# A six-stage transformer layer: the last product's low parts move from GpSimd to VectorE, its stores to the sync queue, and every loop gets a branch-prefetch hint

## The chip, the cores and the metric

One core of a Trainium2 chip runs the program. It has TensorE (PE, matrix products), VectorE (DVE), ScalarE (ACT), GpSimd (POOL) and SyncE (SP), which here only issues DMAs. The metric is the device time of one execution in microseconds (us), the median over several runs.

## What is computed

A layer with cross attention and a quantised feed-forward block on x of 8 x 1024 x 512. Shortened to its core:

```
x = x + attention(layernorm(x), ctx, ctx, causal)              # 16 heads of 32
x_q = round(layernorm(x) * s1) / s1                            # 16-bit grid
hidden = gelu(x_q @ W_in_int8 + b_in)                          # 512 -> 2048
s = 32767 / max|hidden|
h_q = clip(round(hidden * s), -32768, 32767) / s
out = x + h_q @ W_out_int8 + b_out                             # 2048 -> 512
```

The last two lines are the stage that the change rewrites.

## The kernel before, in words

Six functions run one after another, each with its own semaphores and a block that all engines leave together: project_queries, project_context, attend, merge, expand and contract. Every engine has its own instruction list and its own loop (`Fori`); the order of an engine's work is the order in which the code writes it, and engines meet only at semaphores. The loops run over chunks of 512 tokens (`CH`), 16 in all (`NCH`), two chunks to an iteration; attend has 16 turns with 15 of them in its loop, merge 4.

**contract** (lines 1349 to 1496 of the profile) computes the last two lines above. A chunk's hidden values lie in DRAM as 16 blocks of 128 x 512; four of them (`HP`) make a piece of 128 x 2048, and a chunk has four pieces (`NP`). The on-chip buffer `h` holds eight pieces, that is two chunks.

- SP loads each piece (L1383; the wait on L1381 is for the low part of the piece that the slot held before) and the residual `x1` (L1391, after the sums `y` of two chunks earlier).
- DVE turns a piece into the quantised values (`integers`): scale and upper clip (L1441), lower clip and addition of the rounding constant (L1443), and four instructions of 512 columns that subtract the constant and multiply by a weight-scale ratio per block (L1446).
- ACT rounds the result to 16-bit floats, `hi` (L1468). POOL computes `lo`, the remainder `h - hi` (L1404), and adds the output bias to `x1`, four instructions to a chunk (L1411).
- PE multiplies `hi` and `lo` with the weights, 32 matmuls of 128 x 128 by 512 columns to a piece (L1493), into four accumulators of a chunk; two sets of four take turns.
- DVE scales the accumulators and adds `x1`: `y` (L1457), four instructions to a chunk. ACT's queue stores `y` (L1475), 1 MB to a chunk.

`hi` and `lo` have four slots, one for each piece of a chunk, so a piece's slot is free when PE has read the same piece of the chunk before (`s_mm`). In its loop DVE does the four pieces of chunk n + 1 and then the `y` of chunk n. The loop prepares one chunk beyond the last: n + 1 reaches 16, and chunk 0 is loaded and prepared again, 17 chunks in all. The output does not use it.

## Time and profile before

| | us |
|---|---|
| median of 3 runs | 4151.69 (4151.02 to 4153.42) |
| the profiled execution, its own time | 4151.6 |
| its span, first to last instruction | 4149.7 |
| PE busy over the span | 3647.3 (88%) |
| DVE busy | 2902.4 (70%) |
| POOL busy | 2143.9 (52%) |
| ACT busy | 1991.8 (48%) |
| mean granted TensorE clock | 0.93 |

How to read it: times are from one profiled execution and counted from the span's start. Busy time is time in which an engine had an instruction in execution, and an instruction that is held up while it runs counts as busy for all of it. An engine's shares are averages over six stages with different limits, so each stage is read by itself. "Idle before" is the time between two instructions of an engine, with the engine or the DMA that ended it.
### The profile page before, as it was taken

The page shows a single profiled execution, that of the slowest core. Times are in us where ns is not written, and L with a number is a line of the kernel's source. Part 1 is how long each engine was busy: PE and PEld are TensorE (multiplying, and loading weights), DVE is VectorE, ACT ScalarE, POOL GpSimd, SP SyncE. Part 2 cuts the span into 40 slices and gives each one's busy share as a digit, 9 for nine tenths or more (in the row PEclk, how much of TensorE's full clock was granted, in tenths as well). Part 3 has the DMA queues.
Part 4 walks back from the last instruction along what each step waited for, and adds up shares of the span by engine and source line. Part 5 has one row for each costly group of instructions (what it writes and reads, how often), then busy time and mean ns, then how long its engine had stood idle before and what let it go on. Part 6 is the DMA issues. An engine that isn't in the chain of part 4 may idle for free. (4 is left out here: it accounts for less than half of the span.)

```text
span 4149.7 us, 62975 instructions
## 1 busy us (share of the span) xinstructions
PE 3647.3 (88%) x19143; PEld 1336.8 (32%) x19143; DVE 2902.4 (70%) x4161; ACT 1991.8 (48%) x2238; POOL 2143.9 (52%) x1454
## 2 busy tenths in 40 slices
PE   5979995989899998999999999988879997887785
PEld 3434441222222222222222222224434443333332
DVE  6766665767676676666767676647754445999999
ACT  4542222656556565655656565555645554222222
POOL 0000002767677676767767676777631111666666
PEclk8999996999999999999999999999989998988887
DMA  5754543121211212122121212218844445434442
GB/s 195 240 178 165 173 156 96 37 66 47 66 51 57 62 46 71 45 62 62 47 62 49 69 50 59 61 41 287 283 187 188 197 192 212 180 146 179 182 169 94
DMA packets 211454, 498.83 MB, mean 120 GB/s; under 512 B 25924, under 2 KB 84036, under 8 KB 184004
## 3 DMA queue, kind: packets, MB, share of 16 engines
q1 hardware_dynamic: 179048, 396.46, 29.1%
q10 hardware_dynamic: 32256, 100.67, 6.3%
q8 instruction: 58, 0.95, 0.1%
q14 instruction: 92, 0.75, 0.1%
HBM read 261.63 MB, written 184.55 MB: 108 GB/s over the span
## 5 line engine op out<-in xcount | busy, mean ns | idle before, releaser
L735 DVE TENSOR_REDUCE p_half_max<-p_scores 128x1 f32<-128x512 f32 x2040 | 1313.0, 686 | 600.1 <-PE p_scores L873 562.5
L687 POOL TENSOR_TENSOR p_pair_sum<-p_probT 128x512 f32<-128x512 f32 x1024 | 1289.3, 1272 | 616.1 <-ACT p_probT L841 603.9
L841 ACT ACTIVATE p_probT<-p_scoresT 128x1024 f32<-128x1024 f32 x1024 | 1033.6, 1025 | 800.0 <-PE p_scoresT L891 400.1
L891 PE MATMUL p_scoresT<-p_qs,p_ks 106*128 106x512 f16 x2048 | 678.1, 399 | 140.0 <-DMA p_qs<-p_lo 118.7
L873 PE MATMUL p_scores<-p_ks,p_qs 96*128 96x512 f16 x2048 | 704.9, 397 | 46.2 <-DMA p_qs<-p_lo 27.4
L900 PE MATMUL p_acc<-p_probT,p_v 128*32 128x512 f32 x4112 | 570.4, 628 | 0.2 <-ACT p_probT L841 0.2
L1404 POOL TENSOR_TENSOR p_lo<-p_h,p_hi 128x2048 f16<-128x2048 f32 x68 | 291.2, 4282 | 233.7 <-ACT p_hi L1468 233.7
L1340 PE MATMUL p_acc<-p_hi,all_win 128*128 128x512 f16 x1024 | 388.9, 380 | 12.0 <-POOL p_lo L1245 12.0
L1493 PE MATMUL p_acc<-all_wout,p_hi 128*128 128x512 f16 x1024 | 289.2, 409 | 115.9 <-POOL p_lo L1404 115.9
L1340 PE MATMUL p_acc<-p_lo,all_win 128*128 128x512 f16 x1024 | 388.9, 380 | 0.0
L891 PEld LDWEIGHTS p_scoresT<-p_qs,p_ks 106*128 106x128 f16 x2048 | 182.0, 100 | 632.7 <-ACT p_probT L841 330.3
L873 PEld LDWEIGHTS p_scores<-p_ks,p_qs 96*128 96x128 f16 x2048 | 194.3, 99 | 572.1 <-DVE p_half_max L735 357.4
L1468 ACT ACTIVATE p_hi<-p_h 128x2048 f16<-128x2048 f32 x68 | 130.0, 1911 | 510.0 <-DVE p_h L1446 510.0
L1446 DVE TENSOR_SCALAR p_h<-p_h,p_rel 128x512 f32<-128x512 f32 x272 | 348.2, 1339 | 2.4
L1291 DVE TENSOR_REDUCE p_high<-p_g 128x1 f32<-128x2048 f32 x64 | 146.3, 2286 | 245.3 <-ACT p_g L1322 245.3
L1493 PE MATMUL p_acc<-all_wout,p_lo 128*128 128x512 f16 x1024 | 281.4, 400 | 0.0
L1322 ACT ACTIVATE p_g<-p_acc,p_b_in,p_alpha 128x512 f32<-128x512 f32 x256 | 193.8, 777 | 172.7 <-PE p_acc L1340 172.6
L906 PE MATMUL p_acc_sum<-p_pair_sum,p_ones 128*32 128x512 f32 x2056 | 273.8, 605 | 0.8 <-POOL p_pair_sum L687 0.8
L1245 POOL TENSOR_TENSOR p_lo<-p_raw,p_hi 128x2048 f16<-128x2048 f32 x17 | 69.3, 4076 | 382.1 <-ACT p_hi L1307 382.1
L894 PE MATMUL p_scoresT<-p_tri,p_diag 128*128 128x128 f16 x1024 | 227.3, 222 | 0.0
L318 PE MATMUL p_acc<-p_hi,qkv_w_hi 128*128 128x512 f16 x512 | 194.6, 380 | 0.0
L318 PE MATMUL p_acc<-p_lo,qkv_w_hi 128*128 128x512 f16 x512 | 194.6, 380 | 0.0
(186 smaller groups left out, 4269.9 us busy)
## 6 DMA issues: line engine op xcount, KB each, us to landing
p_h<-h_s SPq DMA_DIRECT2D x68, 1024.0 KB, 12.0
h_s<-p_g SPq DMA_DIRECT2D x64, 1024.0 KB, 3.9
p_x<-x SPq DMA_DIRECT2D x35, 1024.0 KB, 7.8
p_ctx<-ctxT SPq DMA_DIRECT2D x33, 1024.0 KB, 5.3
p_oT<-oT_s SPq DMA_DIRECT2D x36, 512.0 KB, 4.5
p_raw<-xnT_s SPq DMA_DIRECT2D x17, 1024.0 KB, 6.5
p_raw<-kT_s SPq DMA_DIRECT2D x33, 512.0 KB, 4.3
p_raw<-qT_s SPq DMA_DIRECT2D x33, 512.0 KB, 5.2
```

The lines of the kernel that those rows point to most:

```text
L318: last = pe.matmul(bank, stationary(a, k), moving(b, k), start=(k == 0 and n == 0), stop=(k == KD - 1 and n == 2))
L687: pool.tensor_tensor(pair_sum[:, p % 2, j, :], probT[:, p % 2, j, 0, :], probT[:, p % 2, j, 1, :], ALU.add).then_inc(s_pre, 1)
L735: dve.tensor_reduce(half_max[:, slot, h * 4 + n // 2, n % 2:n % 2 + 1], scores[:, bank_of(t, p, n), :], axis=AX.X, op=ALU.max, negate=True ...
L841: act.activation(probT[:, p % 2, j, :, :], scoresT[:, j % 2, :, :], ACT.Exp).then_inc(s_exp, 1)
L873: pe.matmul(scores[:, bank, :], qs[par][0:QK, half, h, qt * P:(qt + 1) * P], ks[par][0:QK, h, kh * CH:(kh + 1) * CH], start=True, stop=Tru ...
L891: last = pe.matmul(bank, ks[par][:, j, kt * P:(kt + 1) * P], qs[par][:, half, j, :], start=True, stop=not diagonal)
L900: last = pe.matmul(acc[j * HD:(j + 1) * HD, :], v[par][:, 2 * p + k, j * HD:(j + 1) * HD], probT[:, p % 2, j, k, :], start=(p == 0 and k = ...
L906: last = pe.matmul(acc_sum[j * HD:(j + 1) * HD, :], ones[:, 0:HD], pair_sum[:, p % 2, j, :], start=(p == 0), stop=(p == 3))
L1340: last = pe.matmul(acc[:, o % 8, :], win16[:, k, f * P:(f + 1) * P], part[:, c, k, :], start=(k == 0 and part is hi), stop=(k == KD - 1 an ...
L1404: pool.tensor_tensor(lo[:, p, :, :], h[:, c * NP + p, :, :], hi[:, p, :, :], ALU.subtract).then_inc(s_lo, 1)
L1446: dve.tensor_scalar(h[:, slot, f, :], h[:, slot, f, :], ROUND, rel[:, p * HP + f:p * HP + f + 1], ALU.subtract, ALU.mult).then_inc(s_int, 1)
L1493: last = pe.matmul(acc[:, c * 4 + t, :], part[:, p, f, t * P:(t + 1) * P], wout16[:, p * HP + f, :], start=(p == 0 and f == 0 and part is hi),
```

## The change

- ACT does scale and rounding in one instruction, `h * scale + ROUND` (`rounded`, now L1501). DVE clips in the rounded domain, one instruction (now L1462), and then one instruction of 2048 columns subtracts the constant and multiplies by the ratio, which is a broadcast tensor now (L1464).
- `lo` is computed by DVE (L1471); POOL keeps the bias.
- The order on DVE and ACT is skewed by a piece: clip and scale of piece p, then the low part of piece p - 1; on ACT rounding of piece p, then `hi` of piece p - 1.
- The surplus chunk is gone: the last turn stands outside the loop on SP, DVE and ACT.
- SP issues the stores, after the loads of a turn; the last chunk is stored tile by tile, 256 KB each.
- PE takes the last piece of each chunk tile by tile: the eight matmuls of one accumulator, then the next accumulator. `s_mm` counts seven steps to a chunk (three pieces, four tiles), and DVE waits for each tile before its `y`.

```diff
+def loop(eng, start, end):
...
+    return eng.bass.Fori(start, end, engines=[eng.engine], hint_back_edge=True)
...
-            with sync.Fori(0, NCH // 2) as i:
+            with loop(sync, 0, NCH // 2) as i:
...
+        SCALED = 7
+        STEPS = NP - 1 + CT
+        def pieces_read(n, p):
+            return n * STEPS + (p + 1 if p < NP - 1 else STEPS)
...
-            load(0, 0)
-            with sync.Fori(0, NCH // 2) as i:
+            def store(n, count, rows):
+                sync.wait_ge(s_y, count)
+                sync.sem_inc(s_mark, 1)
+                sync.dma_start(out[bass.ds(n * CH + rows.start * P, (rows.stop - rows.start) * P), :].rearrange("(t p) d -> p t d", p=P),
+                               y[:, rows, :]).then_inc(s_ys, 16)
+            def turn(i, first, last):
                 for c in range(2):
                     n = i * 2 + c
                     sync.wait_ge(s_y, n * CT + CT)
                     sync.sem_inc(s_mark, 1)
                     sync.dma_start(x1[:, c, :, :], x1_s[bass.ds(n * P, P), :, :]).then_inc(s_x[c], 16)
-                    load(n + 1, 1 - c)
+                    if not (last and c == 1):
+                        load(n + 1, 1 - c)
+                    if not (first and c == 0):
+                        store(n - 1, n * CT + 2 * CT, slice(0, CT))
+            sync.sem_inc(s_ys, 16)
+            load(0, 0)
+            turn(0, True, False)
+            with loop(sync, 1, NCH // 2 - 1) as i:
+                turn(i, False, False)
+            turn(NCH // 2 - 1, False, True)
+            for t in range(CT):
+                store(NCH - 1, (NCH + 1) * CT + t + 1, slice(t, t + 1))
+            sync.wait_ge(s_ys, (NCH + CT) * 16)
...
-            def low_parts(n, c):
-                for p in range(NP):
-                    pool.wait_ge(s_hi, n * NP + p + 1)
-                    pool.wait_ge(s_mm, n * NP + p + 1)
-                    pool.tensor_tensor(lo[:, p, :, :], h[:, c * NP + p, :, :], hi[:, p, :, :], ALU.subtract).then_inc(s_lo, 1)
-            low_parts(0, 0)
-            with pool.Fori(0, NCH // 2) as i:
+            pool.memset(ones[:, :], 1.0).then_inc(s_c, 1)
+            pool.wait_ge(s_c, 2 * 16 + 2)
+            with loop(pool, 0, NCH // 2) as i:
                 for c in range(2):
                     pool.wait_ge(s_x[c], i * 16 + 16)
                     for t in range(CT):
                         pool.tensor_tensor(x1[:, c, t, :], x1[:, c, t, :], bias[:, :], ALU.add).then_inc(s_xb, 1)
-                    low_parts(i * 2 + (c + 1), 1 - c)
...
-            def integers(chunk, c, turn):
+            assert steps[0] == SCALED
+            def integers(chunk, c, p):
+                slot = c * NP + p
+                n = chunk * NP + p
+                v = h[:, slot, :, :]
+                dve.wait_ge(s_rnd, n + 1)
+                dve.tensor_scalar(v, v, ROUND - 32768.0, ROUND + 32767.0, ALU.max, ALU.min).then_inc(s_int, 1)
+                dve.wait_ge(s_int, n * 2 + 1)
+                dve.scalar_tensor_tensor(v, v, ROUND, rel[:, p * HP:(p + 1) * HP].unsqueeze(2).to_broadcast([P, HP, CH]),
+                                         ALU.subtract, ALU.mult).then_inc(s_int, 1)
+            def low_parts(chunk, c, p):
+                n = chunk * NP + p
+                dve.wait_ge(s_hi, n + 1)
+                dve.wait_ge(s_mm, pieces_read(chunk, p))
+                dve.tensor_tensor(lo[:, p, :, :], h[:, c * NP + p, :, :], hi[:, p, :, :], ALU.subtract).then_inc(s_lo, 1)
+            def pieces(chunk, c):
                 for p in range(NP):
-                    slot = c * NP + p
-                    n = chunk * NP + p
-                    v = h[:, slot, :, :]
-                    dve.wait_ge(s_h[slot], turn * 16 + 16)
-                    dve.tensor_scalar(v, v, sc[:, 3:4], 32767.0, ALU.mult, ALU.min).then_inc(s_int, 1)
-                    dve.wait_ge(s_int, n * (2 + HP) + 1)
-                    dve.tensor_scalar(v, v, -32768.0, ROUND, ALU.max, ALU.add).then_inc(s_int, 1)
-                    dve.wait_ge(s_int, n * (2 + HP) + 2)
-                    for f in range(HP):
-                        dve.tensor_scalar(h[:, slot, f, :], h[:, slot, f, :], ROUND, rel[:, p * HP + f:p * HP + f + 1],
-                                          ALU.subtract, ALU.mult).then_inc(s_int, 1)
-            integers(0, 0, 0)
-            with dve.Fori(0, NCH // 2) as i:
+                    integers(chunk, c, p)
+                    if p > 0:
+                        low_parts(chunk, c, p - 1)
+                low_parts(chunk, c, NP - 1)
+            pieces(0, 0)
+            def turn(i, last):
                 for c in range(2):
-                    integers(i * 2 + (c + 1), 1 - c, i + c)
-                    dve.wait_ge(s_mm, (i * 2 + c) * NP + (NP + 4))
+                    if not (last and c == 1):
+                        pieces(i * 2 + (c + 1), 1 - c)
                     dve.wait_ge(s_xb, (i * 2 + c) * CT + CT)
                     dve.wait_ge(s_ys, (i * 2 + c) * 16 + 16)
                     for t in range(CT):
+                        dve.wait_ge(s_mm, (i * 2 + c) * STEPS + (STEPS + NP + t))
                         dve.scalar_tensor_tensor(y[:, t, :], acc[:, c * 4 + t, :], sc[:, 2:3], x1[:, c, t, :], ALU.mult, ALU.add).then_inc(s_y, 1)
+            with loop(dve, 0, NCH // 2 - 1) as i:
+                turn(i, False)
+            turn(NCH // 2 - 1, True)
...
-            def high_parts(chunk, c):
+            def rounded(chunk, c, p, turn):
+                slot = c * NP + p
+                act.wait_ge(s_h[slot], turn * 16 + 16)
+                act.activation(h[:, slot, :, :], h[:, slot, :, :], ACT.Identity, bias=offset[:, 0:1], scale=sc[:, 3:4]).then_inc(s_rnd, 1)
+            def high_parts(chunk, c, p):
+                n = chunk * NP + p
+                act.wait_ge(s_int, (n + 1) * 2)
+                act.wait_ge(s_mm, pieces_read(chunk, p))
+                act.activation(hi[:, p, :, :], h[:, c * NP + p, :, :], ACT.Copy).then_inc(s_hi, 1)
+            def pieces(chunk, c, turn):
                 for p in range(NP):
-                    n = chunk * NP + p
-                    act.wait_ge(s_int, (n + 1) * (2 + HP))
-                    act.wait_ge(s_mm, n + 1)
-                    act.activation(hi[:, p, :, :], h[:, c * NP + p, :, :], ACT.Copy).then_inc(s_hi, 1)
-            high_parts(0, 0)
-            with act.Fori(0, NCH // 2) as i:
+                    rounded(chunk, c, p, turn)
+                    if p > 0:
+                        high_parts(chunk, c, p - 1)
+                high_parts(chunk, c, NP - 1)
+            act.wait_ge(s_chain, SCALED)
+            pieces(0, 0, 0)
+            with loop(act, 0, NCH // 2 - 1) as i:
                 for c in range(2):
-                    high_parts(i * 2 + (c + 1), 1 - c)
-                    act.wait_ge(s_y, (i * 2 + c) * CT + (3 * CT))
-                    act.dma_start(out[bass.ds((i * 2 + c) * CH, CH), :].rearrange("(t p) d -> p t d", p=P), y[:, :, :]).then_inc(s_ys, 16)
-            act.wait_ge(s_ys, NCH * 16 + 16)
+                    pieces(i * 2 + (c + 1), 1 - c, i + c)
+            pieces(NCH - 1, 1, NCH // 2 - 1)
...
-                        for f in range(HP):
-                            for part in (hi, lo):
-                                for t in range(CT):
-                                    last = pe.matmul(acc[:, c * 4 + t, :], part[:, p, f, t * P:(t + 1) * P], wout16[:, p * HP + f, :],
-                                                     start=(p == 0 and f == 0 and part is hi),
-                                                     stop=(p == NP - 1 and f == HP - 1 and part is lo))
-                        last.then_inc(s_mm, 1)
+                        if p < NP - 1:
+                            for f in range(HP):
+                                for part in (hi, lo):
+                                    for t in range(CT):
+                                        last = product(c, p, f, part, t)
+                            last.then_inc(s_mm, 1)
+                        else:
+                            for t in range(CT):
+                                for f in range(HP):
+                                    for part in (hi, lo):
+                                        last = product(c, p, f, part, t)
+                                last.then_inc(s_mm, 1)
```

DVE in contract, one piece at the top of the loop, before (`p_h` is the piece in place, `p_rel` the ratios; ISA and REGISTER_ALU are waits and register arithmetic):

```order
L1450 UNCONDITIONAL_BRANCH
L1450 ISA
L1441 TENSOR_SCALAR p_h<-p_h,p_sc 128x2048
L1442 ISA
L1443 TENSOR_SCALAR p_h<-p_h 128x2048
L1444 REGISTER_ALU
L1446 TENSOR_SCALAR p_h<-p_h,p_rel 128x512 x4
```

and now, the first piece, the second, and the low part of the first (`p_lo`):

```order
L1492 UNCONDITIONAL_BRANCH
L1492 BRANCH_PREFETCH_HINT
L1492 ISA
L1462 TENSOR_SCALAR p_h<-p_h 128x2048
L1463 ISA
L1464 SCALAR_TENSOR_TENSOR p_h<-p_h,p_rel 128x2048
L1461 REGISTER_ALU
L1462 TENSOR_SCALAR p_h<-p_h 128x2048
L1463 ISA
L1464 SCALAR_TENSOR_TENSOR p_h<-p_h,p_rel 128x2048
L1470 ISA
L1471 TENSOR_TENSOR p_lo<-p_h,p_hi 128x2048
```

Six instructions of a piece became three: one with a constant operand and two that read two tensors; the low part stands a piece behind.

POOL in contract, the end of its code before (`p_x` is `x1`):

```order
L1407 UNCONDITIONAL_BRANCH
L1407 ISA
L1411 TENSOR_TENSOR p_x<-p_x,p_b_out 128x512 x4
L1402 ISA
L1404 TENSOR_TENSOR p_lo<-p_h,p_hi 128x2048
L1402 REGISTER_ALU
L1404 TENSOR_TENSOR p_lo<-p_h,p_hi 128x2048
L1402 REGISTER_ALU
L1404 TENSOR_TENSOR p_lo<-p_h,p_hi 128x2048
L1402 REGISTER_ALU
L1404 TENSOR_TENSOR p_lo<-p_h,p_hi 128x2048
L1411 TENSOR_TENSOR p_x<-p_x,p_b_out 128x512 x4
```

and now:

```order
L1423 UNCONDITIONAL_BRANCH
L1425 MEMSET p_ones 2x128
L1427 UNCONDITIONAL_BRANCH
L1427 BRANCH_PREFETCH_HINT
L1427 ISA
L1431 TENSOR_TENSOR p_x<-p_x,p_b_out 128x512 x8
L1427 REGISTER_ALU
L1427 COMPARE_AND_BRANCH
L1355 UNCONDITIONAL_BRANCH
```

The bias is all that is left on POOL, and it no longer stands behind the low parts of the chunk before.

SP at the end of a loop iteration, before (`p_h` is a load of a piece; the stores of `y` stood on ACT's queue, L1475):

```order
L1381 REGISTER_ALU
L1383 ISA
L1383 DMA p_h<-h_s 128x2048
L1386 REGISTER_ALU
L1386 COMPARE_AND_BRANCH
```

and now:

```order
L1394 ISA
L1394 DMA p_h<-h_s 128x2048
L1397 REGISTER_ALU
L1399 ISA
L1399 DMA out<-p_y 128x4x512
L1416 REGISTER_ALU
L1416 COMPARE_AND_BRANCH
```

The store of the chunk before stands behind the four loads of a turn and ahead of the next `x1`.

## Rows read from the trace of the kernel before

**Rows 1.** Busy time of the engines in two stretches: expand, contract.

```profile
core 0: us, PE busy (x) PEld busy (x) DVE busy (x) ACT busy (x) POOL busy (x), PEclk, DMA share, GB/s
3059.80:3503.30 443.50, 443.49 (x2048) 200.64 (x2048) 203.54 (x118) 231.06 (x278) 65.23 (x16) 1.00 0.47 185
3515.60:4149.70 634.10, 488.42 (x2048) 209.41 (x2048) 624.26 (x472) 129.95 (x68) 405.33 (x132) 0.85 0.41 163
```

**Rows 2.** Groups of contract: busy us, mean ns, then idle before and who ended it.

```profile
L1446 DVE TENSOR_SCALAR p_h<-p_h,p_rel 128x512 f32<-128x512 f32 x272 | 348.2, 1339 | 2.4
L1404 POOL TENSOR_TENSOR p_lo<-p_h,p_hi 128x2048 f16<-128x2048 f32 x68 | 291.2, 4282 | 233.7 <-ACT p_hi L1468 233.7
L1468 ACT ACTIVATE p_hi<-p_h 128x2048 f16<-128x2048 f32 x68 | 130.0, 1911 | 510.0 <-DVE p_h L1446 510.0
```

**Rows 3.** Timeline of DVE, one chunk of contract: start us, us.

```profile
3656.70 4.61 DVE L1441 TENSOR_SCALAR p_h<-p_h,p_sc 128x2048 f32<-128x2048 f32 x1
...
3668.08 1.27 DVE L1441 TENSOR_SCALAR p_h<-p_h,p_sc 128x2048 f32<-128x2048 f32 x1
3669.39 1.23 DVE L1443 TENSOR_SCALAR p_h<-p_h 128x2048 f32<-128x2048 f32 x1
3670.65 5.34 DVE L1446 TENSOR_SCALAR p_h<-p_h,p_rel 128x512 f32<-128x512 f32 x4
3675.91 1.27 DVE L1441 TENSOR_SCALAR p_h<-p_h,p_sc 128x2048 f32<-128x2048 f32 x1
...
3691.61 2.71 DVE L1457 SCALAR_TENSOR_TENSOR p_y<-p_acc,p_sc,p_x 128x512 f32<-128x512 f32 x4
3694.25 4.62 DVE L1441 TENSOR_SCALAR p_h<-p_h,p_sc 128x2048 f32<-128x2048 f32 x1
```

**Rows 4.** Timeline of POOL and PE in that chunk.

```profile
3660.19 7.28 POOL L1411 TENSOR_TENSOR p_x<-p_x,p_b_out 128x512 f32<-128x512 f32 x4
3670.18 4.35 POOL L1404 TENSOR_TENSOR p_lo<-p_h,p_hi 128x2048 f16<-128x2048 f32 x1 [2.70 <-ACT p_hi L1468]
...
3674.58 1.89 PE L1493 MATMUL p_acc<-all_wout,p_hi 128*128 128x512 f16 x4 [6.96 <-POOL p_lo L1404]
```

**Rows 5.** Groups elsewhere: instructions like the new ones of DVE and ACT.

```profile
L415 DVE SCALAR_TENSOR_TENSOR p_lo<-p_ctx,p_sc,p_hi 128x2048 f16<-128x2048 f32 x17 | 39.8, 2343 | 3.4 <-ACT p_hi L467 3.4
L1275 DVE TENSOR_SCALAR p_raw<-p_raw 128x2048 f32<-128x2048 f32 x17 | 20.9, 1227 | 0.6
L467 ACT ACTIVATE p_hi<-p_ctx,p_sc 128x2048 f16<-128x2048 f32 x17 | 33.9, 1994 | 14.9 <-DMA p_ctx<-ctxT 14.9
```

**Rows 6.** Single lines, ns min/median/max: DVE with POOL busy, POOL idle; a bias add.

```profile
L1109 DVE SCALAR_TENSOR_TENSOR p_shift<-p_mv,p_rstd x64: 159/447/1175, 2811.7 to 3035.9; 128x1 f32<-128x1 f32 x64
L182 DVE SCALAR_TENSOR_TENSOR p_shift<-p_mv,p_rstd x18: 161/162/164, 11.3 to 261.1; 128x4 f32<-128x4 f32 x18
L1065 POOL TENSOR_TENSOR p_x<-p_x,p_bo x68: 1257/1272/1287, 2803.9 to 3033.4; 128x512 f32<-128x512 f32 x68
```

**Rows 7.** Timeline: contract on DVE and ACT, first instruction, last sums, last store.

```profile
3515.75 1.28 DVE L1441 TENSOR_SCALAR p_h<-p_h,p_sc 128x2048 f32<-128x2048 f32 x1 [0.82 <-DMA p_h<-h_s]
...
4142.05 2.71 DVE L1457 SCALAR_TENSOR_TENSOR p_y<-p_acc,p_sc,p_x 128x512 f32<-128x512 f32 x4
...
4144.93 0.38 ACTq L1475 DMA_DIRECT2D out<-p_y  x1
```

**Rows 8.** DMAs: KB each, median us from issue to landing.

```profile
p_h<-h_s SPq DMA_DIRECT2D x68, 1024.0 KB, 12.0
p_b_out<-b_out SPq DMA_DIRECT2D x1, 256.0 KB, 2.7
```

**Rows 9.** PE's closing branch in attend, and waits: us in total, times, longest.

```profile
L982 PEldq COMPARE_BRANCH  x15: 76/215/3862, 830.8 to 2670.3; - x15
...
PE p_scoresT L891 <- DMA p_qs<-p_lo: 118.7, 29, 5.0
PE p_scoresT L891 <- issue: 16.2, 14, 3.8
```

More of the change, by code:

```diff
@@ L213, in _ @@
             low_weights(3)
-            with dve.Fori(0, NCH // 2) as i:
+            with loop(dve, 0, NCH // 2) as i:
                 for c in range(2):
@@ L266, in _ @@
             high_weights(3)
-            with act.Fori(0, NCH // 2) as i:
+            with loop(act, 0, NCH // 2) as i:
                 for c in range(2):
@@ L301, in _ @@
             pe.wait_ge(s_parts, 1)
-            with pe.Fori(0, NCH // 2) as i:
+            with loop(pe, 0, NCH // 2) as i:
                 for c in range(2):
@@ L385, in _ @@
             load(0, 0)
-            with sync.Fori(0, NCH // 2) as i:
+            with loop(sync, 0, NCH // 2) as i:
                 for c in range(2):
@@ L429, in _ @@
             low_part(0, 0)
-            with dve.Fori(0, NCH // 2) as i:
+            with loop(dve, 0, NCH // 2) as i:
                 for c in range(2):
@@ L470, in _ @@
             high_part(0, 0)
-            with act.Fori(0, NCH // 2) as i:
+            with loop(act, 0, NCH // 2) as i:
                 for c in range(2):
@@ L496, in _ @@
             pe.wait_ge(s_chain, 1)
-            with pe.Fori(0, NCH // 2) as i:
+            with loop(pe, 0, NCH // 2) as i:
                 for c in range(2):
@@ L647, in _ @@
             turn(0, True, False)
-            with sync.Fori(1, TURNS - 1) as i:
+            with loop(sync, 1, TURNS - 1) as i:
                 turn(i, False, False)
@@ L698, in turn @@
                                                    ALU.mult).then_inc(s_out, 1)
-            with pool.Fori(0, TURNS - 1) as i:
+            with loop(pool, 0, TURNS - 1) as i:
                 turn(i, False)
@@ L795, in turn @@
                                 normaliser(blk, (n - 3) // 2)
-            with dve.Fori(0, TURNS - 1) as i:
+            with loop(dve, 0, TURNS - 1) as i:
                 turn(i, False)
@@ L853, in turn @@
                                 split(n, p // 2, p % 2)
-            with act.Fori(0, TURNS - 1) as i:
+            with loop(act, 0, TURNS - 1) as i:
                 turn(i, False)
@@ L980, in turn @@
                         max_tile(7)
-            with pe.Fori(0, TURNS - 1) as i:
+            with loop(pe, 0, TURNS - 1) as i:
                 turn(i, False)
@@ L1045, in _ @@
             load_oT(1, 1)
-            with sync.Fori(0, TURNS) as i:
+            with loop(sync, 0, TURNS) as i:
                 for q in range(CPT):
@@ L1071, in _ @@
                 add_bias(t, 0)
-            with pool.Fori(0, TURNS) as i:
+            with loop(pool, 0, TURNS) as i:
                 for t in range(NT):
@@ L1091, in magnitude @@
                 dve.tensor_reduce(high[:, t:t + 1], xn[:, t, :], axis=AX.X, op=ALU.max, apply_absolute_value=True).then_inc(s_high, 1)
-            with dve.Fori(0, TURNS) as i:
+            with loop(dve, 0, TURNS) as i:
                 for t in range(NT):
@@ L1140, in _ @@
             act.wait_ge(s_eps, 1)
-            with act.Fori(0, TURNS) as i:
+            with loop(act, 0, TURNS) as i:
                 for t in range(NT):
@@ L1173, in transposes @@
                 last.then_inc(s_tr, 1)
-            with pe.Fori(0, TURNS) as i:
+            with loop(pe, 0, TURNS) as i:
                 for t in range(NT):
@@ L1224, in _ @@
             load(0, 0)
-            with sync.Fori(0, NCH // 2) as i:
+            with loop(sync, 0, NCH // 2) as i:
                 load(i * 2 + 1, 1)
@@ L1280, in _ @@
             integers(0, 0)
-            with dve.Fori(0, NCH // 2) as i:
+            with loop(dve, 0, NCH // 2) as i:
                 for p in range(NP):
@@ L1310, in _ @@
             act.wait_ge(s_scale, 2)
-            with act.Fori(0, NCH // 2) as i:
+            with loop(act, 0, NCH // 2) as i:
                 for o in range(2 * FT):
@@ L1331, in _ @@
             pe.wait_ge(s_chain, 1)
-            with pe.Fori(0, NCH // 2) as i:
+            with loop(pe, 0, NCH // 2) as i:
                 for o in range(2 * FT):
@@ L1449, in _ @@
-            integers(0, 0, 0)
-            with dve.Fori(0, NCH // 2) as i:
+            assert steps[0] == SCALED
[8 more added lines that the diff above has]
+                                         ALU.subtract, ALU.mult).then_inc(s_int, 1)
@@ L1470, in _ @@
-            high_parts(0, 0)
-            with act.Fori(0, NCH // 2) as i:
+            def rounded(chunk, c, p, turn):
[7 more added lines that the diff above has]
+                act.activation(hi[:, p, :, :], h[:, c * NP + p, :, :], ACT.Copy).then_inc(s_hi, 1)
@@ L1483, in _, with product @@
             spread_max(pe, "pe", both[:, :], 2, tops, acc[:, 0, :], ident, ones, s_pe0, s_top)
             pe.wait_ge(s_chain, 2)
-            with pe.Fori(0, NCH // 2) as i:
+            def product(c, p, f, part, t):
+                return pe.matmul(acc[:, c * 4 + t, :], part[:, p, f, t * P:(t + 1) * P], wout16[:, p * HP + f, :],
+                                 start=(p == 0 and f == 0 and part is hi), stop=(p == NP - 1 and f == HP - 1 and part is lo))
+            with loop(pe, 0, NCH // 2) as i:
```

23 lines of the change are left out of this document (9 added, 14 removed).

## The prediction, made before the changed kernel was run

> **What bounds the kernel now.** The change touches two things: the loops of all six stages, by one instruction each, and the last stage, contract, by nearly everything. So I first took the busy time by stretch and looked for what a stage is limited by. In expand PE is busy for 443.49 of 443.50 us with 2048 matmuls, 0.2165 us each at full clock (2.4 GHz). Contract issues the same 2048 matmuls and takes 634.1 us; there DVE is busy 624.26 us, PE 488 [rows 1]. So PE could do a chunk in 128 x 0.2165 = 27.7 us, and DVE sets the pace.
>
> Second view, the groups of contract: what is DVE busy with? Its 512-column instruction (L1446) takes 1339 ns on average although one of 2048 columns takes 1227 elsewhere [rows 2, 5]. Third view, the timeline. A chunk goes from 3656.70 to 3694.25, 37.55 us [rows 3]: a first piece of 11.38 us, three of 7.84 (3668.08 to 3675.91 is one), 2.64 us for the four sums y. In the undisturbed piece two instructions take 2.57 us with their gaps and the four of L1446 take 5.34. POOL's low part starts at 3670.18 and lasts 4.35 us [rows 4]; DVE issues L1446 at 3670.65 and is done 1.5 us after POOL is. So DVE stands still while POOL works: the two share something, and a piece is the sum of both. The first piece is longer by 11.38 - 7.84 = 3.54 us because POOL also adds the bias four times in it (7.28 us in the record, interleaved with DVE). ACT and PE wait: ACT was idle 510 us for DVE [rows 2], PE 6.96 us in this chunk for POOL's low part, after which four matmuls took 1.89 us [rows 4] and the mean granted clock is 0.85 [rows 1]. DVE plus POOL is the bound, and the rest has slack.
>
> **The change, part by part.** The sum is made on the profiled execution, 4151.6 us with a span of 4149.7; the median is 4151.69, so no correction is needed. Contract runs from DVE's first instruction, 3515.75 [rows 7], to the end: 634.0 us.
>
> *A piece.* Removed: one scale (1.27), one clip (1.23), four L1446, and POOL's 4.35. Added on DVE: one clip with two constants, for which L1275 gives 1.23; one scalar_tensor_tensor of 2048 columns in 32 bits and one tensor_tensor of 2048. No tensor_tensor of that size runs on DVE before. The nearest row is L415, two tensors in, 2048 columns: 2.34 [rows 5]. Below it lies the one-tensor 1.23, which would need both tensors read at that rate, and nothing indicates it; I take 2.34 for both. With three gaps of 0.03 a piece costs 6.0 us instead of 7.84.
>
> *The adds of the bias.* POOL keeps four a chunk. Do they still hold DVE up, now that two of its three instructions are of another kind? Line L1109, 128 x 1 with two on-chip tensors, ran between 159 and 1175 ns, median 447, in the stage where POOL is busy; its like L182 took 161 to 164 with POOL idle, and one add takes 1.27 [rows 6]. So two-tensor instructions are held up as well. Price: the 3.54 us a chunk that the adds cost before; bounds 4 x (447 - 162) ns = 1.1 and 4 x 1.27 = 5.1. By the Trainium skill ("SBUF — State Buffer", section "Who interferes with whom") a DVE instruction with two on-chip inputs is blocked for the whole of a GpSimd instruction that reads there. Taken literally that is the upper bound, and the sum below would be 16 x 1.5 = 25 us longer; the measured 3.54 decides.
>
> *A chunk* in the steady state is then 4 x 6.0 + 2.64 + 3.54 = 30.2 us against PE's 27.7. DVE stays the bound.
>
> *ACT* gets a rounding per piece, for which L467 (scale from a tensor) gives 1.99, beside 1.91 for hi: 15.6 us a chunk in 30.2, on an engine that idled. Its new wait order (rounding of p, hi of p - 1) holds DVE only if hi comes late: after a clip and scale DVE does 6 us of other work, the next scale and a low part, while ACT needs 1.91 + 1.99. At a chunk's end the last low part needs hi of the last piece, 1.91 us, under 2.34 of the low part before. Nothing is exposed but the very first rounding, 2.0 us.
>
> *SP.* The store of y is behind its loads, six DMAs of 1 MB from one queue in a burst each chunk (before, five and one from ACT's). SP now waits for y(n - 1) ahead of the store, and the next x1 and loads are queued behind it; but x1 waited for the same y before, and the loads' low parts are older. Loads land 12.0 us after issue in the burst of before [rows 8], one more MB is some 4 us, and ACT asks for the first of them a chunk less a rounding after the burst, 28 us. Covered.
>
> *PE's tile order.* Eight matmuls into one bank are expand's pattern, 0.2165 us. No cost; at the end the first three tiles' sums and stores hide under PE.
>
> *The surplus chunk.* Before, DVE prepared a 17th chunk ahead of the last y (272 / 4 = 68 pieces [rows 2]). Now the last y waits for PE alone.
>
> *The hint.* One instruction at 51 tops of iterations on PE (8, 8, 15, 4, 8 and 8 in the six stages). PE's closing branch took 215 ns in the median [rows 9] and PE in expand had no gap from it [rows 1]; a hint of a tenth of a microsecond hides under PE's queued work. In attend some branches took up to 3.86 us; all waits of this kind sum to 16.2 us in 14 [rows 9], that is 13.2 over the median. But PE waits 118.7 us in 29 places of the same stage for loads of its operands, about 4.1 each, two a turn: a branch that returns sooner only waits longer there. I take zero.
>
> *Sum for contract.* First rounding 2.1; 64 pieces x 6.0 = 384.0; 14 sums y ahead of the last low part, x 2.64 = 37.0; adds 16 x 3.54 = 56.6: the last low part is done after 479.7 us. PE began this chunk when its first low part was there, 14.4 us earlier (two pieces without low part 7.3, three low parts 7.1), and needs 27.7: 13.3 more. Last sum 0.8, store of 256 KB 2.7 by the bias load of that size [rows 8] (at most 4.8, what the whole 1 MB took to the end before [rows 7]), ending 0.5. Total 497.0 against 634.0: 137 us gone. **4151.6 - 137 = 4015 us.** Of it 103 are 14 periods of 37.55 made 30.2; 28 lie behind the last but one y; 6 at the start.
>
> **Rivals.**
>
> 1. *The adds don't hold two-tensor instructions.* Then only clips are delayed, one or two a chunk at 3.54 / 4 each: 26.6 + 1.3 = 27.9, next to PE's 27.7. Contract takes 497.0 - 16 x 2.24 = 461 us, the kernel **3979**. For it: the y, which read PSUM and one on-chip tensor, are 2.71 in both rows [rows 3, 7], so not every DVE instruction is held. Against it: L1109 [rows 6].
> 2. *The hint pays.* If the slow branches in attend were on the path, 13 us come off on top: **4002**. Against it: the operand waits [rows 9]. By the Trainium skill ("Runtime: NRT & Kernel Launch", section "Instruction fetch mechanics") a taken branch to code outside the fetched window waits for a fetch. The median of 215 ns shows that this rarely happened here.
> 3. *The hint stalls its engine.* If marking the branch starts a fetch that the engine waits for, at the 3.86 us of the slowest branch [rows 9], and on SP too, so that attend's waits for loads don't absorb it: 51 x 3.86 = 197 us lost against 137 won, **4212, slower than before**. It decides from 137 / 51 = 2.7 us a top. Nothing before shows a hint; for it speaks only that a fetch has that price, against it that most branches find their code present.
> 4. *The hint does nothing at all.* That is in my sum already.
>
> A lowered PE clock is no rival: PE will be idle some 2.5 us a chunk, and even if the clock fell as at 3674.58, where four matmuls took 1.89 us in place of 0.87, the loss comes out of that idle time as long as DVE is the bound.
>
> **How the numbers follow.** Forecast 0.84, rival 1 0.09, rival 2 0.04, rival 3 0.03. Around the forecast, the bounds of the add give -39 to +25 us; 0.05 us more or less on each of 128 two-tensor instructions gives 6; a hint of 0.2 us exposed at all 51 tops gives 10. Range 3979 to 4048: it takes in rivals 1 and 2 and the upper bound of the adds with some of the rest. A measurement of this kernel can tell 0.2%, 8 us, from no change. Faster by more: the forecast and rivals 1 and 2, 0.97. Rival 3 is slower for a stall above (137 + 8) / 51 = 2.8 us (0.02); between 2.5 and 2.8 it lands within 0.2% (0.01).
>
> **What would show it.** In contract: the two 2048-column instructions at 2.34 us, most of them, and four a chunk at 3.2 to 3.6; DVE busy nearly all the time, first-to-first piece distance between chunks 30.2 us; POOL's adds at 1.3 to 3.6 us in the record; PE idle once a chunk for 2 to 3 us, ended by DVE's low part. In attend the same length and the operand waits grown by what branches lose. Wrong would be: DVE waiting for ACT or for loads, chunks of 28 us (rival 1), gaps of microseconds at the tops of iterations (rival 3), or two-tensor instructions that take other than 2.3 us undisturbed.

## The result, and the profile after

| | before | after |
|---|---|---|
| median, us | 4151.62 (4 runs, 4151.02 to 4153.42) | 4011.58 (4 runs, 4009.17 to 4012.36) |
| ratio, 95% interval | | 0.9661 [0.9644, 0.9678] |
| profiled execution, its own time, us | 4151.6 | 4010.84 |
| its span, us | 4149.7 | 4007.9 |
| contract, first work on a piece to the end, us | 634.0 | 484.4 |
| mean granted TensorE clock | 0.93 | 0.954 |

The kernel is faster by 140 us; 137 were forecast, and the range held. The rows that answer to those of before follow. First the busy time by stretch, expand and contract (columns as in [rows 1]).

```profile
3066.20:3509.70 443.50, 442.91 (x2047) 200.05 (x2045) 203.53 (x118) 231.48 (x279) 65.27 (x16) 1.00 0.47 185
3523.50:4007.90 484.40, 446.69 (x2048) 198.28 (x2048) 470.38 (x256) 247.73 (x128) 173.91 (x64) 0.98 0.52 203
```

DVE is still busy nearly all of contract (470 of 484 us), PE 447. POOL's 405 us of [rows 1] have become 174, and the granted clock is 0.98: after the first 16 us of contract it stayed at 1.0, and no pause of PE lowered it.

The groups of the instructions that are new or have changed their kind (columns as in [rows 2]):

```profile
L1431 POOL TENSOR_TENSOR p_x<-p_x,p_b_out 128x512 f32<-128x512 f32 x64 | 173.9, 2747 | 296.1 <-DMA p_x<-x_s 296.1
L1471 DVE TENSOR_TENSOR p_lo<-p_h,p_hi 128x2048 f16<-128x2048 f32 x64 | 164.7, 2589 | 0.0
L1464 DVE SCALAR_TENSOR_TENSOR p_h<-p_h,p_rel 128x2048 f32<-128x2048 f32 x64 | 161.9, 2529 | 2.2
L1501 ACT ACTIVATE p_h<-p_h,p_offset,p_sc 128x2048 f32<-128x2048 f32 x64 | 131.6, 2080 | 13.6 <-DVE p_sc L1453 13.6
L1462 DVE TENSOR_SCALAR p_h<-p_h 128x2048 f32<-128x2048 f32 x64 | 110.3, 1723 | 2.2 <-ACT p_h L1501 2.2
```

The means mix instructions that POOL held up with undisturbed ones, so the timeline of DVE is needed, one chunk of contract (it answers to [rows 3]), and POOL's in the same chunk (to [rows 4]):

```profile
3700.09 1.22 DVE L1462 TENSOR_SCALAR p_h<-p_h 128x2048 f32<-128x2048 f32 x1
...
3704.80 2.29 DVE L1464 SCALAR_TENSOR_TENSOR p_h<-p_h,p_rel 128x2048 f32<-128x2048 f32 x1
3707.01 2.29 DVE L1471 TENSOR_TENSOR p_lo<-p_h,p_hi 128x2048 f16<-128x2048 f32 x1
3709.21 2.30 DVE L1462 TENSOR_SCALAR p_h<-p_h 128x2048 f32<-128x2048 f32 x1
3711.55 3.24 DVE L1464 SCALAR_TENSOR_TENSOR p_h<-p_h,p_rel 128x2048 f32<-128x2048 f32 x1
3714.71 3.36 DVE L1471 TENSOR_TENSOR p_lo<-p_h,p_hi 128x2048 f16<-128x2048 f32 x1
3717.99 2.28 DVE L1462 TENSOR_SCALAR p_h<-p_h 128x2048 f32<-128x2048 f32 x1
...
3726.95 2.72 DVE L1490 SCALAR_TENSOR_TENSOR p_y<-p_acc,p_sc,p_x 128x512 f32<-128x512 f32 x4
3729.59 1.22 DVE L1462 TENSOR_SCALAR p_h<-p_h 128x2048 f32<-128x2048 f32 x1
```

```profile
3708.24 10.96 POOL L1431 TENSOR_TENSOR p_x<-p_x,p_b_out 128x512 f32<-128x512 f32 x4 [18.55 <-DMA p_x<-x_s]
```

A chunk takes 3729.59 - 3700.09 = 29.50 us. Undisturbed, the clip takes 1.22 us and the two-tensor instructions 2.29 each, 2.21 from one start to the next (3707.01 to 3709.21): a piece is 1.25 + 2.21 + 2.21 = 5.67 us, and a chunk without disturbance 4 x 5.67 + 2.64 = 25.32. While POOL adds the bias, four instructions in a row, two clips and two with two tensors, are longer by 1.08, 0.95, 1.07 and 1.06 us, one for each add. The adds thus cost 29.50 - 25.32 = 4.18 us a chunk.

The start of contract and its end, from timelines of ACT, DVE and PE (they answer to [rows 7] and the PE row of [rows 4]):

```profile
3523.48 4.08 ACT L1501 ACTIVATE p_h<-p_h,p_offset,p_sc 128x2048 f32<-128x2048 f32 x2 [13.55 <-DVE p_sc L1453]
...
3983.72 1.04 PE L1531 MATMUL p_acc<-all_wout,p_hi 128*128 128x512 f16 x4 [1.69 <-DVE p_lo L1471]
...
3988.11 4.49 DVE L1471 TENSOR_TENSOR p_lo<-p_h,p_hi 128x2048 f16<-128x2048 f32 x2
...
3999.78 0.75 DVE L1490 SCALAR_TENSOR_TENSOR p_y<-p_acc,p_sc,p_x 128x512 f32<-128x512 f32 x1 [4.54 <-DMA out<-p_y]
...
4004.65 0.75 DVE L1490 SCALAR_TENSOR_TENSOR p_y<-p_acc,p_sc,p_x 128x512 f32<-128x512 f32 x1 [0.98 <-PE p_acc L1531]
```

PE waits once a chunk for DVE's low part, 1.69 us in the chunk shown. The last low part is done at 3992.6, 469.1 us after the first rounding; the rest takes 15.3.

For the hint, PE's lines in two kernels follow: after, and the same kernel with the hint switched off (the experiment `e2_no_hints` below). Each row gives ns min/median/max, then the first and last start. L352 is the barrier ahead of attend, L988 attend's closing branch, L524 the barrier behind attend, L1198 the one ahead of contract, L1525 PE's first instruction of contract, which waits for nothing.

```profile
L352 PEldq EVENT_SEMAPHORE  x1: 51/51/51, 639.3 to 639.3; - x1
L988 PEldq COMPARE_BRANCH  x15: 80/216/228, 833.5 to 2672.9; - x15
L524 PEldq EVENT_SEMAPHORE  x1: 51/51/51, 2798.0 to 2798.0; - x1
L1198 PEldq EVENT_SEMAPHORE  x1: 51/51/51, 3514.5 to 3514.5; - x1
L1525 PEldq EVENT_SEMAPHORE  x1: 51/51/51, 3520.4 to 3520.4; - x1
```

```profile
L352 PEldq EVENT_SEMAPHORE  x1: 51/51/51, 638.3 to 638.3; - x1
L988 PEldq COMPARE_BRANCH  x15: 83/4280/4894, 831.8 to 2669.6; - x15
L524 PEldq EVENT_SEMAPHORE  x1: 51/51/51, 2793.8 to 2793.8; - x1
L1198 PEldq EVENT_SEMAPHORE  x1: 51/51/51, 3509.5 to 3509.5; - x1
L1525 PEldq EVENT_SEMAPHORE  x1: 51/51/51, 3509.7 to 3509.7; - x1
```

And PE's waits in attend, of after and then of the kernel without hints (us in total, times, longest; before is in [rows 9]):

```profile
PE p_scoresT L897 <- DMA p_qs<-p_lo: 135.8, 30, 5.0
...
PE p_scoresT L897 <- issue: 4.3, 14, 0.3
```

```profile
PE p_scoresT L897 <- DMA p_qs<-p_lo: 90.8, 20, 5.0
PE p_scoresT L897 <- issue: 46.8, 14, 4.9
```

The hint does what it says: no closing branch of PE in attend is longer than 0.23 us, where before the longest took 3.86 [rows 9] and without the hint the median was 4.28. Yet attend is not shorter. A turn (14 from the first branch to the last) takes (2672.9 - 833.5) / 14 = 131.4 us with the hint and 131.3 without: what the branch gives back, the wait for the operands' DMA takes (90.8 us become 135.8). And at the entry of contract PE stands still for 5.9 us between barrier and first instruction, against 0.2.

### The profile page after: what moved, and what is told of

The parts are those of the page before. It is cut to its first block and busy times, and to the rows that moved or that the text cites. A ratio compares the mean times of both kernels' runs of the same rounds, so it can differ in the third digit from the quotient of the medians.

```text
span 4007.9 us, 62855 instructions
## 1 busy us (share of the span) xinstructions
PE 3598.6 (90%) x19143; PEld 1323.0 (33%) x19143; DVE 2751.7 (69%) x3946; ACT 2108.8 (53%) x2298; POOL 1911.1 (48%) x1386
## 5 line engine op out<-in xcount | busy, mean ns | idle before, releaser
L897 PE MATMUL p_scoresT<-p_qs,p_ks 106*128 106x512 f16 x2048 | 676.4, 399 | 148.8 <-DMA p_qs<-p_lo 135.8
L1431 POOL TENSOR_TENSOR p_x<-p_x,p_b_out 128x512 f32<-128x512 f32 x64 | 173.9, 2747 | 296.1 <-DMA p_x<-x_s 296.1
L1531 PE MATMUL p_acc<-all_wout,p_lo 128*128 128x512 f16 x1024 | 295.2, 380 | 0.0
L324 PE MATMUL p_acc<-p_hi,qkv_w_lo 128*128 128x512 f16 x512 | 194.2, 379 | 0.0
```

The costliest lines, as they stand in the source:

```text
L324: last = pe.matmul(bank, stationary(a, k), moving(b, k), start=(k == 0 and n == 0), stop=(k == KD - 1 and n == 2))
L897: last = pe.matmul(bank, ks[par][:, j, kt * P:(kt + 1) * P], qs[par][:, half, j, :], start=True, stop=not diagonal)
L1531: return pe.matmul(acc[:, c * 4 + t, :], part[:, p, f, t * P:(t + 1) * P], wout16[:, p * HP + f, :], start=(p == 0 and f == 0 and part is ...
```

## The experiments

Theory: DVE's undisturbed instructions plus what POOL's adds hold up set contract's pace; the low part's move is most of the gain; the hint's price lies outside contract's loop. The rivals are those of the prediction: adds that hold nothing, a hint that pays, a hint that costs nothing. The ten kernels ran in three sets, each beside runs of the kernel before on the same chip (medians 4150.79, 4152.37 and 4152.82 us); a ratio is to those of its own set. The changed kernel's own 4011.58 us are from the set of the result.

### What the hint costs

`e1_hints_only` is the kernel before with the hint in every loop; `e2_no_hints` is the changed kernel without:

```diff
-            with pe.Fori(0, NCH // 2) as i:
+            with loop(pe, 0, NCH // 2) as i:
...
-    return eng.bass.Fori(start, end, engines=[eng.engine], hint_back_edge=True)
+    return eng.bass.Fori(start, end, engines=[eng.engine], hint_back_edge=False)
```

> The kernel before with the hint on every loop and nothing else. The changed kernel's contract stage starts some 7 us later than before, and I have two theories for it. (a) The hint costs a little at each top of an iteration: 4 to 8 us over the program, so 4156 to 4160 us, ratio 1.001 to 1.002; in attend the closing branches all at 0.2 us and the turns no shorter. (b) It is variation between runs: 4150 to 4154 us, ratio within 0.001 of 1. If the hint paid through the slow branches of attend, it would be 4140 or less.

> The changed kernel with the hint off in every loop. (a) The hint costs: 4004 to 4008 us, 4 to 8 below the changed kernel's 4011.6. (b) It does nothing: 4010 to 4013. Contract's period stays at 29.5 us in both.

Measured: 4159.45 us, ratio 1.0021 [1.0012, 1.003], and 4001.28 us, 0.9636 [0.9622, 0.9649]. The hint alone costs 8.7 us on the kernel before and 10.3 on the changed one. The first is clear of noise within its own set. For the second the intervals of the two ratios overlap, but the runs don't: at most 4001.9 us without the hint, at least 4009.17 with it. My zero was wrong, and rival 2 (the hint pays 13 us) has the wrong sign.

Where? Two pairs of complements on the changed kernel: the hint on PE alone and on all engines but PE; the hint in attend's loops alone and in all other stages.

```diff
-    return eng.bass.Fori(start, end, engines=[eng.engine], hint_back_edge=True)
+    return eng.bass.Fori(start, end, engines=[eng.engine], hint_back_edge=eng is eng.bass.tensor)
...
-def loop(eng, start, end):
+def loop(eng, start, end, hint=False):
...
+    return eng.bass.Fori(start, end, engines=[eng.engine], hint_back_edge=hint)
...
-            with loop(pe, 0, TURNS - 1) as i:
+            with loop(pe, 0, TURNS - 1, True) as i:
```

> The changed kernel with the hint in PE's loops alone (six hints instead of one in every engine's loops). Theory A (each engine's hint delays that engine at the entry and top of its loops, and the critical path passes over several engines there, so the 10 us are spread): 4002 to 4007 us, a part of the way from 4001.3 (no hint) to 4011.6 (all). Rival B (PE's own hints cost it all, since PE is on the path in five of the six stages): 4010 to 4013 us. Rival C (PE's hints cost nothing): 4000 to 4002 us.

> The changed kernel with the hint in the loops of every engine but PE, the complement of the last. Theory A (spread over engines): 4004 to 4010 us, its excess over 4001.3 and that of the kernel with PE's hints alone together 8 to 12 us. Rival B (PE's own hints cost it all): 4000 to 4003 us. Rival C (the other engines' hints cost it all): 4010 to 4013 us.

> The changed kernel with the hint in attend's five loops alone, where the slow closing branches are. What is to be told apart is where the 10 us of the hints lie. Theory A (they lie in every stage, some 3 us of them in attend, which took 2158.7 us from barrier to barrier with hints and 2155.5 without): 4002 to 4005 us, PE's closing branches at 0.2 us, its first instruction of contract 0.1 us after the barrier. Rival B (attend's hints cost nothing and the 10 us lie in the other loops, at the entry of contract above all, where PE's first instruction came 5.85 us after the barrier): 4000 to 4002 us. Rival C (attend's hints gain, since the slow branches of up to 4.9 us go, and the others lose more than 10): 3985 to 3998 us.

> The complement: the hint in every loop but attend's. Theory A (some 7 of the 10 us): 4006 to 4009 us, with the gap of 5.3 to 5.9 us between the barrier and PE's first instruction of contract. Rival B (all 10 us): 4009 to 4013 us, with that gap. Rival C: over 4013 us.

| hint in | us | ratio [95%] | attend, barrier to barrier | contract: barrier to PE's first |
|---|---|---|---|---|
| no loop | 4001.28 | 0.9636 [0.9622, 0.9649] | 2155.5 | 0.2 |
| PE's loops | 4004.42 | 0.9646 [0.9633, 0.9659] | 2157.6 | 0.1 |
| all but PE's | 4004.18 | 0.9646 [0.9633, 0.966] | 2156.7 | 1.3 |
| attend | 4005.24 | 0.9646 [0.9633, 0.9659] | 2158.7 | 0.1 |
| all but attend | 4008.58 | 0.9652 [0.9639, 0.9666] | 2156.0 | 5.5 |
| all | 4011.58 | 0.9661 [0.9644, 0.9678] | 2158.7 | 5.9 |

All four lie between the ends, as theory A wants, and no part has the whole price. By stage the parts add up: attend 4.0, the rest 7.3, together 11.3 of 10.3. By engine the medians don't: 3.1 and 2.9, together 6.0, under the 8 to 12 that theory A wanted (and 4005.24 lies just above its 4005). But runs of one of these kernels lie up to 8.8 us apart, and the intervals overlap with their neighbours', so a part of 3 us is a point estimate, no more, and whether the engines' parts add up is not decided.

Two places can be read in the traces as well. Attend is 3.2 us longer when all its loops have the hint, although its branches are shorter; in the six kernels of this kind it takes 2158.6 to 2160.7 us, in the four without any hint there 2154.9 to 2156.4. And the standstill of PE ahead of contract appears only when PE and the other engines have hints in the other stages (5.3 us in `e1_hints_only` also). It delays PE's first product there by less than its length, because without it PE waited for the bias load until 3512.82, 3.1 us after its first instruction: some 2.7 us are lost.

In the profiled executions of after and of the kernel without hints contract's first work starts 7.7 us apart (3523.48 and 3515.74). By the lines above, 1.0 us of this lies ahead of attend, 3.2 in attend, 0.8 in merge and expand and 2.7 at the entry of contract. From there to the end both take 484.4 us, so contract's own loops lose nothing.

The profile also counts DMA packets of the kind "instruction" (queue, kind: packets, MB, share of the DMA engines). Those of queue 8 over the whole span, first after, then without hints, then before:

```profile
q8 instruction: 21, 0.34, 0.0%
...
q8 instruction: 121, 1.98, 0.2%
...
q8 instruction: 58, 0.95, 0.1%
```

Between the first and the last closing branch of attend, after has none of these packets, the kernel without hints 99, and the kernel before 36, all in the turns of its four slow branches. In all kept traces together PE closes attend's loop 180 times. Each of the 36 branches that take over 1 us (3.3 to 4.9) ends 1.3 to 1.8 us after the end of such a packet; none of the 144 short ones has one. Ahead of contract, each of the six kernels with the standstill (5.1 to 5.9 us) has one such packet in it, which ends 1.3 to 1.5 us before PE's first instruction (after: from 3518.02 for 0.93 us), and the six others have none. By these times PE waits for code in both places. The traces don't show why, with hints, the code behind the loop has not been fetched by then, nor what passes in the 2.6 to 3.5 us between the barrier and that packet.

### What POOL's adds cost

`e4_adds_twice` gives POOL four more adds a chunk, into a buffer that nothing reads; `e5_adds_with_y` leaves them as they are, but lets them start only when the chunk's last low part is done, beside the sums y.

```diff
...
                     pool.wait_ge(s_x[c], i * 16 + 16)
+                    pool.wait_ge(s_sp, i * 2 * CT + (c * CT + CT))
                     for t in range(CT):
+                        pool.tensor_tensor(spare[:, t, :], bias[:, :], bias[:, :], ALU.add).then_inc(s_sp, 1)
                         pool.tensor_tensor(x1[:, c, t, :], x1[:, c, t, :], bias[:, :], ALU.add).then_inc(s_xb, 1)
```

```diff
                     pool.wait_ge(s_x[c], i * 16 + 16)
+                    pool.wait_ge(s_lo, i * 8 + (c * NP + NP + 8))
```

> The changed kernel with four more adds a chunk on POOL (bias plus bias into a spare tile), the result unchanged. Theory: the adds hold DVE up, 4.2 us a chunk for four; eight take 8 to 8.7, the period goes from 29.5 to 33.5 to 34, and the kernel to 4011.6 + 16 x 4.2 = 4075 to 4082 us, with 8 long DVE instructions a chunk. Rival: DVE's 29.5 us come from something else (load traffic, semaphores) and POOL only waits itself: period 29.5 and no change.

> The changed kernel with one more wait on POOL: the adds of a chunk start when the last low part of that chunk is done, so that they meet the sums y, which read PSUM and one on-chip tensor. Theory: about two of the four adds fall into the 2.64 us of the sums and cost nothing, the other two hold DVE as before (2.1 us). DVE's chunk is then 25.3 + 2.1 = 27.4 us, under PE's 27.7; the period becomes 27.7 to 28, and the kernel 4011.6 - 15 x 1.6 = 3983 to 3990 us. Rival: the sums are held up too, or the order of the adds doesn't matter: period 29.5, no change.

Measured: `e4_adds_twice` 4043.25 us, ratio 0.9743 [0.9728, 0.9758], 31.7 above after, half of the 63 to 70 that were expected. DVE in one chunk of it:

```profile
3815.14 2.06 DVE L1466 TENSOR_SCALAR p_h<-p_h 128x2048 f32<-128x2048 f32 x1
3817.23 3.24 DVE L1468 SCALAR_TENSOR_TENSOR p_h<-p_h,p_rel 128x2048 f32<-128x2048 f32 x1
3820.39 3.12 DVE L1475 TENSOR_TENSOR p_lo<-p_h,p_hi 128x2048 f16<-128x2048 f32 x1
3823.44 2.29 DVE L1466 TENSOR_SCALAR p_h<-p_h 128x2048 f32<-128x2048 f32 x1
3825.76 3.01 DVE L1468 SCALAR_TENSOR_TENSOR p_h<-p_h,p_rel 128x2048 f32<-128x2048 f32 x1
3828.70 6.40 DVE L1475 TENSOR_TENSOR p_lo<-p_h,p_hi 128x2048 f16<-128x2048 f32 x2
```

Over their undisturbed lengths these seven are longer by 0.84, 0.95, 0.83, 1.07, 0.72 and, the last two together, 1.90: 6.3 us for eight adds. The adds do hold DVE, and more of them hold it more, but the price of one is not fixed: of eight, seven met a DVE instruction that could be held (the last one runs on beside the sums y), and the held-up time is between 0.7 and 1.1 us. My sum with a fixed price was wrong.

`e5_adds_with_y`: 3984.56 us, 0.9598 [0.9585, 0.9611], as expected, 27 us under after. Busy time of a stretch of contract, then DVE and POOL:

```profile
3540.00:3950.00 410.00, 410.00 (x1901) 185.74 (x1900) 407.96 (x237) 234.23 (x121) 124.29 (x60) 1.00 0.56 218
```

```profile
3712.48 2.72 DVE L1491 SCALAR_TENSOR_TENSOR p_y<-p_acc,p_sc,p_x 128x512 f32<-128x512 f32 x4
3715.12 1.22 DVE L1463 TENSOR_SCALAR p_h<-p_h 128x2048 f32<-128x2048 f32 x1
3716.36 3.24 DVE L1465 SCALAR_TENSOR_TENSOR p_h<-p_h,p_rel 128x2048 f32<-128x2048 f32 x1
3719.53 2.29 DVE L1463 TENSOR_SCALAR p_h<-p_h 128x2048 f32<-128x2048 f32 x1
...
3739.82 2.72 DVE L1491 SCALAR_TENSOR_TENSOR p_y<-p_acc,p_sc,p_x 128x512 f32<-128x512 f32 x4
```

```profile
3712.64 8.09 POOL L1432 TENSOR_TENSOR p_x<-p_x,p_b_out 128x512 f32<-128x512 f32 x4 [19.26 <-DVE p_lo L1472]
```

POOL adds from 3712.64 on, all through the sums, and they take 2.72 us as ever: what reads PSUM and one on-chip tensor is not held. Only two of the four adds still hold something. The chunk falls to 3739.82 - 3712.48 = 27.34 us on DVE, under PE's 27.6, and now PE is busy for 410.00 of 410.00 us: the bound has changed engines.

### How much of the gain is the low part's move

`e7_low_on_pool` undoes that one thing: the low part goes back to POOL, behind the adds; rounding on ACT, one two-tensor instruction in place of four, stores on SP, last piece tile by tile and hints stay.

```diff
-                dve.tensor_tensor(lo[:, p, :, :], h[:, c * NP + p, :, :], hi[:, p, :, :], ALU.subtract).then_inc(s_lo, 1)
...
+                pool.tensor_tensor(lo[:, p, :, :], h[:, c * NP + p, :, :], hi[:, p, :, :], ALU.subtract).then_inc(s_lo, 1)
```

> The changed kernel with one part undone: the low part (2048 columns, h minus hi) goes back to POOL, four a chunk after the adds; all else of the change stays. Theory (DVE stands still while POOL reads on chip, whichever of its instructions is next): a piece is DVE's clip and two-tensor instruction, 1.25 + 2.21 = 3.46 us, plus some 4 us of POOL's 4.35: 7.5; the chunk 4 x 7.5 + 2.64 + 3.5 to 4.2 for the adds = 36 to 37 us against 29.5, so 4011.6 + 16 x 6.5 to 7.5 = 4115 to 4132 us, hardly under the kernel before: nearly the whole gain is the low part's move. Rival (POOL holds only the two-tensor instruction, 2.21 us of each piece, and the clip runs beside it; DVE and POOL then overlap and POOL's own 4.35 us a piece with 4 adds sets the pace): 4 x 4.35 + 7.3 to 11 = 25 to 28 us, PE the bound at 27.6: 3980 to 3990 us.

Measured: 4106.2 us, ratio 0.9888 [0.9873, 0.9903], a little better than the theory's 4115 and far from the rival's 3990. DVE, one chunk:

```profile
3696.89 3.31 DVE L1478 TENSOR_SCALAR p_h<-p_h 128x2048 f32<-128x2048 f32 x1 [1.40 <-ACT p_h L1508]
...
3711.22 6.03 DVE L1480 SCALAR_TENSOR_TENSOR p_h<-p_h,p_rel 128x2048 f32<-128x2048 f32 x1
3717.17 5.09 DVE L1478 TENSOR_SCALAR p_h<-p_h 128x2048 f32<-128x2048 f32 x1
3722.30 6.04 DVE L1480 SCALAR_TENSOR_TENSOR p_h<-p_h,p_rel 128x2048 f32<-128x2048 f32 x1
3728.26 2.71 DVE L1497 SCALAR_TENSOR_TENSOR p_y<-p_acc,p_sc,p_x 128x512 f32<-128x512 f32 x4
3732.38 3.30 DVE L1478 TENSOR_SCALAR p_h<-p_h 128x2048 f32<-128x2048 f32 x1 [1.41 <-ACT p_h L1508]
```

A low part on POOL holds a DVE instruction up by 6.03 - 2.29 = 3.7 to 3.9 us, the two-tensor one and the clip alike, nearly all of its own length. The chunk is 35.49 us against 29.50, and 16 x 5.99 = 96 us agree with the 94.6 measured. I had four such holds in the sum. Three are seen; the fourth low part starts at the end of the sums, runs through DVE's wait of 1.4 us for ACT's rounding, and still holds the first clip up by 2.1 us (3.30 in place of 1.22). Of the gain of 140 us, 95 are thus the move of one instruction from POOL, where it cost DVE 3.8 us, to DVE, where it costs 2.2; the wait of 1.4 us a chunk, which the changed kernel doesn't have, is part of them. The other parts bring 45 net of the hint. How these divide among the dropped chunk, the merged instructions, the stores and the tile order was not tested.

### Both findings together

`e6_adds_with_y_no_hints` is `e5_adds_with_y` without the hint.

```diff
                     pool.wait_ge(s_x[c], i * 16 + 16)
+                    pool.wait_ge(s_lo, i * 8 + (c * NP + NP + 8))
...
-    return eng.bass.Fori(start, end, engines=[eng.engine], hint_back_edge=True)
+    return eng.bass.Fori(start, end, engines=[eng.engine], hint_back_edge=False)
```

> Both improvements in one: the bias adds beside the sums y, and no hint in any loop. Theory (the two costs lie in different stages, contract's adds and the tops of the other stages, so they add): 3984.6 us of the adds beside y, less the 10.3 us that the hints cost in the changed kernel (4011.6 - 4001.3): 3974 us, bounds 3971 to 3978; contract still bound by PE at 55.25 us for two chunks. Rival (with PE as contract's bound the hint costs nothing there, so part of the 10.3 us was contract's own): 3978 to 3984 us.

Measured: 3972.91 us, ratio 0.9572 [0.9559, 0.9585], as expected: the two add up, and this version beats both kernels, the changed one by 39 us. PE is its bound in contract, busy for 400.00 us of the 400 from 3530 on.

## Why the prediction was right

By its own steps, on the profiled execution (span forecast 4149.7 - 137.0 = 4012.7, measured 4007.9):

| step | forecast | measured | on the span, us |
|---|---|---|---|
| a piece, undisturbed | 6.0 | 5.67 | 64 x -0.33 = -21.1 |
| the adds, a chunk | 3.54 (1.1 to 5.1) | 4.18 | 16 x 0.64 = +10.2 |
| a chunk's sums y | 2.64 | 2.64 | 0 |
| first rounding | 2.1 | 2.2 | +0.1 |
| rest behind the last low part | 17.3 | 15.3 | -2.0 |
| contract's first work begins at | 3515.75 | 3523.48 | +7.7 |

The terms sum to -5.1, the difference is -4.8. So the total is better than its parts: four were mis-sized, and a gain of 23 us met a loss of 18. That DVE with POOL's holds sets contract's pace was right; that the total came out within 0.1% is luck.

**The piece.** The mechanism was right (two 2048-column instructions with two tensors, one clip), the size was that of L415's mean [rows 5], 2.34 us with a gap behind it. The new ones take 2.29, and the next begins 0.08 before that ends: 2.21. I had allowed 6 us for this in the range and needed 21.

**The adds.** They hold DVE's two-tensor instructions, as L1109 [rows 6] suggested, and rival 1 falls. The price taken, 3.54, came from a piece in which the adds met instructions of other kinds [rows 3]; with 4.18 the truth lies between it and the upper bound. The prediction also expected all four holds on two-tensor instructions, at 3.2 to 3.6 us; two of them fell on clips (2.30 and 2.28). By the Trainium skill ("SBUF — State Buffer", section "Who interferes with whom") a DVE instruction with at most one on-chip input does not contend with GpSimd outside the two-port modes, and one with two does against a GpSimd instruction that reads there: the sums y, never held, and the two-tensor instructions, held, agree. The clip has one on-chip input and is held (1.22 us becomes 2.30), so by that rule it runs in a two-port mode, which no row names; it does pass 2048 columns in 1.22 us, where a two-tensor instruction needs 2.29. That the hold lasts a whole GpSimd instruction holds roughly: 0.7 to 1.1 us of an add's 1.27 [rows 6], 3.7 to 3.9 of a low part's 4.35 [rows 4].

**The hint.** The step that failed is "I take zero": contract's first work begins 7.7 us later than before, and in the kernel without hints at 3515.74, as before. In place of nothing the runs show 8.7 and 10.3 us. The reason given for no gain was right and is seen: attend's shorter branches turn into longer waits for operands. That the code behind a hinted loop could come late, and that attend would grow by 3 us, was not thought of. Rival 3 had a loss, but at the wrong place and size (2.7 us at each of 51 tops, 137 us and more). By the Trainium skill ("Runtime: NRT & Kernel Launch", section "Instruction fetch mechanics") a taken branch to code outside the fetched window waits for a fetch; the trace agrees, with instruction packets in all 36 slow branches and in none of the 144 short ones. Why code behind a loop starts late with hints is open.

**What was said to be covered** was: no DVE instruction waits for a rounding but the first (2.2 us in all of contract), the loads land in 11.0 us where 12.0 were assumed, PE idles 1.69 us in the chunk shown (forecast 2 to 3) at full clock. One wait was not foreseen: the first of the last four sums waits 4.54 us for the store of chunk 14, which reads the same buffer; the last sum waits for PE anyway, so it cost nothing.

## What to carry to other kernels

When an off-path engine holds up instructions of the one that sets the pace, its work is on the path: price it by what it adds to the other's instructions, and move it, or place it beside instructions that are not held (here the sums, which read PSUM and one on-chip tensor), before making it faster. Test a control-flow hint by itself: it can make every branch short and the kernel longer. Look for instruction packets in a profile when a branch or the entry of a stage is slow. A sum that comes out within 0.1% may do so by cancelling errors; check it term by term.
